# Two slots per round in a two-layer graph attention kernel on one core

**Trace summary.** The page is one execution under the profiler, slowest core; times in us unless marked ns, Lnnn a source line. Parts: engine busy times, 40 slices in busy tenths (PEclk is TensorE's granted clock), DMA queues, the critical chain, the costliest instruction groups (busy, mean ns, idle before and its releaser), DMA issues.

```text
span 1726.0 us, 54554 instructions
## 1 busy us (share of the span) xinstructions
PE 1688.3 (98%) x22528; PEld 1342.0 (78%) x22528; DVE 1287.3 (75%) x1736; ACT 482.3 (28%) x657; POOL 693.0 (40%) x784
## 2 busy tenths in 40 slices
PE   7999999999999999999999999999999999999996
PEld 5777777787777777777777777777777777777874
DVE  3787787787778777777877777777777777777775
ACT  4222222222222222223332222222222222222221
POOL 2333443443443343345463433343343334334334
PEclk9999999999999999999999999999999999999998
DMA  6244444434443444445544333333333333333333
GB/s 197 75 119 123 129 116 124 132 112 120 121 129 116 125 129 113 119 129 174 150 130 110 101 97 102 107 98 99 106 105 95 103 104 101 100 105 105 78 96 87
DMA packets 151155, 197.67 MB, mean 115 GB/s; under 512 B 27536, under 2 KB 68496, under 8 KB 150928
## 3 DMA queue, kind: packets, MB, share of 16 engines
q1 hardware_dynamic: 150928, 194.17, 40.1%
HBM read 76.62 MB, written 50.33 MB: 74 GB/s over the span
## 4 chain that ended last, share of the span: by engine, by line
PE 94%; DVE 2%; POOL 1%; issue 1%; ACT 1%; DMA 0%; SPq 0%; POOLq 0%; DVEq 0%
PE ps_qk L410 15%; PE ps_qk L411 13%; PE ps_qk L412 13%; PE ps_zy L410 7%; PE ps_zy L412 7%; PE ps_zy L411 7%; PE ps_v L410 7%; PE ps_v L412 7%; PE ps_v L411 7%; PE ps_s L433 6%; PE ps_zy L509 6%; DMA x_in<-x_t 0%; DVE row_sum L638 0%; DVE e_s L633 0%; DVE row_max L629 0%
## 5 line engine op out<-in xcount | busy, mean ns | idle before, releaser
L764 POOL TENSOR_TENSOR e_s<-e_s,row_inv 128x1024 f32<-128x1024 f32 x128 | 243.8, 1905 | 866.5 <-DVE row_inv L642 866.5
L410 PE MATMUL ps_qk<-xt_h,wqk_l 128*128 128x512 f32 x1008 | 412.7, 409 | 13.4 <-DVE xt_l L651 10.8
L411 PE MATMUL ps_qk<-xt_l,wqk_h 128*128 128x512 f32 x1008 | 399.5, 396 | 0.0
L412 PE MATMUL ps_qk<-xt_h,wqk_h 128*128 128x512 f32 x1008 | 399.0, 396 | 0.0
L700 DVE TENSOR_TENSOR v_s<-ps_v,b_v 128x512 f32<-128x512 f32 x128 | 88.5, 691 | 249.8 <-PE ps_v L412 249.8
L410 PEld LDWEIGHTS ps_qk<-xt_h,wqk_l 128*128 128x128 f32 x1008 | 189.5, 188 | 69.3 <-DVE xt_l L651 10.8
L638 DVE TENSOR_REDUCE row_sum<-e_s 128x16 f32<-128x1024 f32 x128 | 156.1, 1219 | 102.3 <-ACT e_s L539 102.3
L412 PEld LDWEIGHTS ps_qk<-xt_h,wqk_h 128*128 128x128 f32 x1008 | 189.9, 188 | 45.6
L411 PEld LDWEIGHTS ps_qk<-xt_l,wqk_h 128*128 128x128 f32 x1008 | 189.9, 188 | 40.4
L410 PE MATMUL ps_zy<-wp_h,y_l 128*128 128x512 f32 x512 | 206.4, 403 | 13.6 <-DVE y_l L743 11.0
L412 PE MATMUL ps_zy<-wp_h,y_h 128*128 128x512 f32 x512 | 205.9, 402 | 0.0
(11 more groups left out here) (49 smaller groups left out, 2101.6 us busy)
## 6 DMA issues: line engine op xcount, KB each, us to landing
p_t<-t_p SPq DMA_DIRECT2D x1024, 64.0 KB, 2.0
x_in<-x_t SPq DMA_DIRECT2D x64, 256.0 KB, 3.1
x_res<-x SPq DMA_DIRECT2D x64, 256.0 KB, 2.9
hidden<-z_out SPq DMA_DIRECT2D x64, 256.0 KB, 2.2
hidden_t<-z_t SPq DMA_DIRECT2D x64, 256.0 KB, 3.1
x_in<-hidden_t SPq DMA_DIRECT2D x256, 64.0 KB, 2.2
x_res<-hidden SPq DMA_DIRECT2D x64, 256.0 KB, 2.8
out<-z_out SPq DMA_DIRECT2D x64, 256.0 KB, 2.2
```

Of the source, the lines that this page charges most:

```text
L410: nc.tensor.matmul(ps, lhs_l(t), rhs_h(t), start=(t == 0), stop=False)
L411: nc.tensor.matmul(ps, lhs_h(t), rhs_l(t), start=False, stop=False)
L412: last = nc.tensor.matmul(ps, lhs_h(t), rhs_h(t), start=False, stop=(t == KT - 1))
L764: nc.gpsimd.tensor_tensor(e, e, row_inv[:].unsqueeze(2).to_broadcast([P, H, NODES]), ALU.mult).then_inc(normed, 1)
```

**Timings so far.**

| | before |
|---|---|
| median of 3 runs | 1729.36 us |
| the profiled execution's own time | 1727.82 us |
| its span in the profile | 1726.0 us |
| TensorE matmul busy | 1688.3 us (98%) |
| VectorE busy | 1287.3 us (75%) |
| GpSimd busy | 693.0 us (40%) |
| ScalarE busy | 482.3 us (28%) |
| share of TensorE in the chain that ended last | 94% |
| mean granted TensorE clock | 0.993 |

**Task.**

```python
qkv = (x @ Wqkv + bqkv).reshape(b, n, 3, h, dh)
qkv = jnp.transpose(qkv, (2, 0, 3, 1, 4))
q, k, v = (qkv[0], qkv[1], qkv[2])
mask = adj + jnp.eye(n, dtype=adj.dtype) > 0
scores = jnp.einsum('bhnd,bhmd->bhnm', q, k) * scale
scores = jnp.where(mask[None, None], scores, jnp.finfo(scores.dtype).min)
attn = jax.nn.softmax(scores, axis=-1)
y = jnp.einsum('bhnm,bhmd->bhnd', attn, v)
y = jnp.transpose(y, (0, 2, 1, 3)).reshape(b, n, e)
return y @ Wproj + bproj
...
x = _layernorm(x + _L0_gnn_ref(x, ...), axis=-1)
x = _layernorm(x + _L1_gnn_ref(x, ...), axis=-1)
```

**Patch.** One round now does two slots on every engine. TensorE does the scores of both slots, then the mixing of both, then eight dense tiles: two for queries and keys, two for values, two projections, two for queries and keys. The tiles alternate between two PSUM banks, `ps_d[0]` and `ps_d[1]`, and ScalarE empties all of them; it also copies the values and the projections to SBUF, GpSimd adds the values' bias, and VectorE adds the residual from SBUF. Scores and mixing of both slots have PSUM of their own. The small softmax and layer norm buffers are doubled, and the shuffle of the attention weights moves both slots with eight DMAs.

```diff
-QKA = [[3], [5], [7], [TILES + 1]]
-QKB = [[4], [6], [TILES], [TILES + 2]]
+QKA = [[6, 7], [TILES + 2, TILES + 3]]
+QKB = [[TILES, TILES + 1], [TILES + 4, TILES + 5]]
...
-        ps_qk = pb("ps_qk", [P, TOK])
-        ps_v = pb("ps_v", [P, E])
-        ps_zy = pb("ps_zy", [P, 2, E])
+        ps_d = [pb(f"ps_d{b}", [P, E]) for b in range(2)]
+        ps_y = pb("ps_y", [P, 2, BOTH, KT, NODES])
...
+                dense(ps_d[t % 2][:],
...
+                if s.has(BOTH):
+                    if s.p == GROUP - BOTH:
+                        pe.wait_ge(qk_kept, s.tiles(TILES - 1))
+                    pe.wait_ge(masked, s.count(BOTH))
+                    pe.sem_inc(passed, 1)
+                    scores(s, BOTH)
+                pe.wait_ge(v_kept, s.count(BOTH))
+                pe.wait_ge(shuffled, s.both(1, MOVES))
+                pe.wait_ge(yl_kept, s.count(0) + YL_CREDIT)
+                pe.sem_inc(passed, 1)
+                mix(0)
+                mix(1).then_inc(pv_done, 1)
+
+                if tiles_early:
+                    for t in early:
...
+                        pe.wait_ge(qk_kept, s.tiles(t - 2))
+                        qk_tile(t, par)
...
+                    for plus in range(BOTH):
+                        if tiles_early:
+                            pe.wait_ge(qk_kept, s.tiles(early[plus]))
+                        else:
+                            pe.wait_ge(z_copied, s.count(plus - 1))
+                        values(s, plus + BOTH)
...
+                for plus in range(BOTH):
+                    pe.wait_ge(yl_kept, s.count(plus + 1) + YL_CREDIT)
+                    if s.has(BOTH):
+                        pe.wait_ge(v_copied, s.count(plus + BOTH + 1))
+                    else:
+                        pe.wait_ge(z_copied, s.count(plus - 1))
+                    project(s, plus)
+
+                if tiles_late:
+                    for i, t in enumerate(late):
...
+                        pe.wait_ge(z_copied, s.count(i + 1))
+                        qk_tile(t, par)
...
+            def copy_v(s, plus):
+                b = plus % 2
+                act.wait_ge(v_done, s.count(plus + 1))
+                nc.scalar.copy(v_s[b][:], ps_d[b][:]).then_inc(v_copied, 1)
+
+            def copy_z(s, plus):
+                b = plus % 2
+                act.wait_ge(proj_done, s.count(plus + 1))
+                act.wait_ge(stored[b], s.ring(plus - 2, 2, 1))
+                if s.layer + 1 < LAYERS:
+                    act.wait_ge(zt_ready, s.count(plus + 1))
+                nc.scalar.copy(z_s[b][:], ps_d[b][:]).then_inc(z_copied, 1)
...
+                act.wait_ge(pv_done, s.both(1))
+                for i in range(BOTH):
+                    nc.scalar.copy(by_graph(y_h[i]), ps_y[:, :, i, :, :]).then_inc(yh_kept, 1)
+                for i, t in enumerate(early):
+                    if tiles_early:
+                        keep_qk(t, par, s.pair(s.tile_pair(t))[0], s.tiles(t))
+                    if s.has(BOTH):
+                        exp(s, BOTH + i)
...
+                for plus in range(BOTH, 2 * BOTH):
+                    if s.has(plus):
+                        copy_v(s, plus)
+                    if s.has(XA + plus - BOTH):
+                        next_xh(s, XA + plus - BOTH)
...
+                for plus in range(BOTH):
+                    copy_z(s, plus)
...
+                if tiles_late:
+                    for t in late:
+                        keep_qk(t, par, s.pair(s.tile_pair(t))[0], s.tiles(t))
...
+            def shift_both(s, plus):
+                for i in range(BOTH):
+                    add_mask(i)
+                    find_max(i, s.count(plus + i + 1))
+                    subtract_max(i, s.count(plus, SOFTMAX_STEPS) + i + 1)
...
+            def sum_both(s, plus):
+                for i in range(BOTH):
+                    dve.wait_ge(exp_done, s.count(plus + i + 1))
+                    sum_rows(i)
+                    invert_sum(i, s.count(plus, SOFTMAX_STEPS) + BOTH + i + 1)
...
+            def slots(s):
+                if s.has(BOTH):
+                    dve.wait_ge(t_ready, s.both(1, HALVES))
+                    dve.wait_ge(s_done, s.both(2))
+                    shift_both(s, BOTH)
+                    sum_both(s, BOTH)
+                dve.wait_ge(yh_kept, s.count(BOTH))
+                for i in range(BOTH):
+                    nc.vector.tensor_tensor(by_graph(y_l[i]), ps_y[:, :, i, :, :], by_graph(y_h[i]).bitcast(FP32),
+                                            ALU.subtract).then_inc(yl_kept, 1)
+                if s.has(BOTH):
+                    dve.wait_ge(shuffled, s.both(1, MOVES))
+                    transpose_both(s, BOTH)
...
+                for plus in range(BOTH):
+                    add_residual(s, plus)
+                    moments(s, plus)
+                if s.layer + 1 < LAYERS:
+                    for plus in range(BOTH):
+                        dve.wait_ge(out_ready, s.count(plus + 1) + OUT_CREDIT)
+                        dve.wait_ge(t_stored[plus], s.ring(plus, 2))
+                        nc.vector.transpose(z_t[plus][:], z_out[plus][:]).then_inc(zt_ready, 1)
...
+            def add_v_bias(s, plus):
+                b = plus % 2
+                pool.wait_ge(v_copied, s.count(plus + 1))
+                nc.gpsimd.tensor_tensor(v_s[b][:], v_s[b][:], b_v[:, s.pair(plus)[0], :], ALU.add).then_inc(v_kept, 1)
...
+                if s.has(BOTH):
+                    for plus in range(BOTH, 2 * BOTH):
+                        normalise(s, plus)
+                    for plus in range(BOTH, 2 * BOTH):
+                        add_v_bias(s, plus)
```

More of the change, by code:

```diff
@@ L139, in gnn_kernel @@
         zt_ready = sem("zt_ready")
-        t_stored = sem("t_stored")
+        t_stored = [sem(f"t_stored{b}") for b in range(2)]
         stored = [sem(f"stored{b}") for b in range(2)]
@@ L209, in count, with both @@
                 return self.j * (UNROLL * each) + each * (self.layer * PAIRS + self.k + plus)
+            def both(self, plus=0, each=1):
+                return self.j * (UNROLL // BOTH * each) + each * ((self.layer * PAIRS + self.k) // BOTH + plus)
             def ring(self, plus, size, more=0):
@@ L245, in pair, with run_slots, switch @@
                 return self.layer, self.j * (UNROLL * P) + (self.k + plus) * P
-        def run_slots(eng, slot, between=None, loops=LOOPS, peel=0):
+        def run_slots(eng, slots, between=None):
             for layer in range(LAYERS):
[L251 to L259, removed]
+                with eng.Fori(0, LOOPS - 1) as j:
+                    for k in range(0, UNROLL, BOTH):
+                        slots(Slot(layer, j, k))
+                for j in range(LOOPS - 1, PAIRS // UNROLL):
+                    for k in range(0, UNROLL, BOTH):
+                        slots(Slot(layer, j, k))
                 if between is not None and layer + 1 < LAYERS:
                     between(layer + 1)
[L263 to L269, removed]
+        def switch(s, j, k):
+            return s.fixed and s.layer + 1 < LAYERS and s.j == j and s.k == k
         def by_graph(y):
@@ L300, in _ @@
             sp.sem_inc(stored[1], LOADED)
+            for b in range(2):
+                sp.sem_inc(t_stored[b], LOADED)
             load_w(0, K0)
@@ L331, in _, with shuffle @@
                 load_x(0, m * P, m % 4)
-            def shuffle():
+            def shuffle(mh):
                 for b in range(2):
                     for nh in range(HALVES):
[L336 to L342, removed]
+                        r_n, r_m = Q * (HALVES * b + nh), Q * (HALVES * b + mh)
+                        sp.dma_start(p_t[r_m:r_m + Q, nh, :, :, :], t_p[r_n:r_n + Q, mh, :, :, :]
+                                     ).then_inc(shuffled, LOADED)
@@ L343, in store, with next_x @@
+            for mh in range(HALVES):
+                sp.wait_ge(t_ready, mh + 1)
+                shuffle(mh)
+            def next_x(s, plus):
+                sp.wait_ge(xt_kept, s.count(plus - 3))
                 sp.sem_inc(passed, 1)
                 layer, row = s.pair(plus)
[L345 to L349, removed]
@@ L351, in slot, with outputs @@
-            def slot(s):
-                switch = s.fixed and s.j == LOOPS and s.layer + 1 < LAYERS
-                if switch and s.k == 0:
+                if layer > 0:
+                    sp.wait_ge(t_stored[plus % 2], s.ring(plus - PAIRS, 2, 1))
+                    sp.sem_inc(passed, 1)
+                load_x(layer, row, (s.k + plus) % 4)
+            def outputs(s, plus):
+                b = (s.k + plus) % 2
+                layer, row = s.pair(plus)
+                sp.wait_ge(out_ready, s.count(plus + 1) + OUT_CREDIT)
+                sp.sem_inc(passed, 1)
+                sp.dma_start(targets[layer][bass.ds(row, P), :], z_out[b][:]).then_inc(stored[b], LOADED)
+                if s.has(plus + BOTH):
+                    next_layer, next_row = s.pair(plus + BOTH)
```

(204 more changed lines are left out.)

311 lines of the change are left out of this document (101 added, 210 removed).

**Estimate beforehand.** TensorE, busy 98% of the span, was taken as the bound; 64 rounds saving 0.39 us each give 25 us, counted as 22 us, with filling and draining unchanged: 1707 us, range 1690 to 1733 us.

**Outcome.** New time over old: 1.130, so slower.

The changed kernel takes 1952.72 us in the median (1951.36 to 1957.67 us, 4 runs), against 1728.59 us for the kernel before in the same series. The ratio is 1.130, with a 95% interval of 1.128 to 1.133: 224 us slower, where 22 us faster was forecast. The profiled execution took 1951.36 us and its span is 1949.0 us.

What follows compares the result with a forecast made beforehand.

Steps and rivals of the forecast that it cites:

- The matmuls are all still done; the round of two slots pays these switches once instead of twice.: On TensorE, switching into scores costs 0.21 us and into the next dense tile 0.18 us; two slots pay this once.
- The forecast's only doubt on issue: Some of the 0.39 us may be issue, which a burst of 128 pays in full; so 22 us was counted.
- The saving by fewer switches: On TensorE around scores and mixing: if all is a price per switch, 64 rounds save 64 x 0.39 = 25 us.
- The new waits stay hidden: VectorE's softmax work fits TensorE's 12.7 us between scores and first projection; ScalarE empties a bank during the next 2.8 us tile.
- the margin of about 1 us: Left of TensorE's 12.7 us after VectorE's 10.5 us and about 1 us for second exponential and inverses.
- The strongest way to be slower: VectorE's round, softmax to transpose, outgrows TensorE's 25.8 us; 64 rounds wait 1 us, about 1771 us; slower overall had 0.13.

Runs made afterwards that it cites:

- run 256: Not a run's label: the 256 short matmuls in a row per slot when the kernel before had its scores issued three times; that kernel took 2277.50 us.

**Why the prediction was wrong.**

The main cause, outright: the two slots' scores and mixing made one run of 256 short matmuls, 512 instructions with their weight loads, and TensorE ran out of instructions inside it nearly every round. The profile after shows 182.4 us of TensorE idle time that nothing but "issue" ended, against 0.9 us in the whole kernel before, and 70 of its 73 waits ended 1.2 to 1.7 us after a block of instructions had landed. The half clock behind most of the breaks costs the rest. With two dense tiles put between scores and mixing, and nothing else changed but the order in which ScalarE empties the tiles and `y`, the time went from 1952.72 back to 1731.79 us.

- **"The matmuls are all still done; the round of two slots pays these switches once instead of twice."** This is the step that failed. It priced a run of 256 by the spread of starts in runs of 64 (0.68 and 0.63 us), as if the instructions behind it were always at hand. The forecast's only doubt on issue was that part of the 0.39 us may not be saved, and the only loss it allowed was another engine holding TensorE up; it had no term by which a longer run costs more than its parts. The runs showed 182.4 us of such idle time. Tripling the score matmuls of the old kernel, which makes its run 256 long, cost 371 us more than the matmuls themselves.
- **The saving by fewer switches, 0.39 us a round, 25 us in all.** Right in size, but only where the run is cut in two. Once the breaks were out, a round took 25.77 us against 2 x 13.08 = 26.16 us: 0.39 us less. The version with the tiles between and long matmuls on either side of the loop's jump took 1694.07 us, 34 us less than the kernel before. Of the 9 us beyond the 25, about 6 are single slots of the kernel before that took longer than 13.08 us (8.8 us in sum, 4.3 of them in one slot where the layer changes, against 2.4 us of longer rounds in that version); the rest is open.
- **The new waits stay hidden.** Right. TensorE waited for ScalarE's emptying for 0.8 us in the whole kernel, and for the low parts from VectorE for 2.6 us. The changed kernel is a mild test of the margin of about 1 us, as its rounds last 30 us; but in the version that took 1694.07 us, with rounds of 25.77 us, the low parts cost 2.7 us.
- **The strongest way to be slower, VectorE's round outgrowing TensorE's.** It did not happen: VectorE waited 227.9 us for the scores, and still 198.7 us in the version that took 1694.07 us. The kernel did become slower, by a way that was not named.

Where the 258 us lie between the changed kernel (span 1949.0 us) and the version that took 1694.07 us (span 1691.5 us): TensorE's issue idle time is 182.4 - 11.1 = 171 us of it, and its busy time 1744.7 - 1659.4 = 85 us, the same matmuls at a lower clock (0.938 against 0.994). The two make 256 us.

That the supply comes in blocks of 256 instructions is read from the breaks and from the packets: in the round behind a jump two breaks lay 256 recorded instructions apart, from round to round the break moved by a fixed 26 matmuls, which makes 768 recorded instructions, three blocks, from one to the next, and 32768 added instructions came in 128 more packets. The Trainium skill, "Runtime: NRT & Kernel Launch", section "Instruction fetch mechanics", states that instructions are refilled in blocks of 256 and that crossing a block is mostly hidden; the trace agrees with the block, by those 256, and not with the hiding in a run of 512 short instructions, as TensorE then idled for 2.5 us in the mean. The same section states that a taken branch whose target lies outside the two blocks at hand waits until the target's block is fetched; the trace agrees, as the taken jump itself lasted 3.3 to 5.2 us in every version of this kernel. It left TensorE idle for 4.4 to 5.1 us where 128 short matmuls stood right before it and for about 0.3 us at most where 24 dense matmuls stood on both sides.

Still open: how much of a break the transfers make. With all steady transfers but the shuffle cut to one row the breaks stayed, 1.8 us instead of 2.5 us long in the mean, and the time of the single run was 1875.00 us. What the shuffle adds is not shown.

**What to carry to other kernels.**

Short instructions in a row are limited by the supply of instructions as well as by the engine: before putting two runs of short matmuls together, count the instructions in the run, weight loads included. Here runs of 256 instructions went through and runs of 512 broke off; nothing between was tried. If a run is that long, keep long matmuls between its halves. A break inside a run of one engine, in which no semaphore is waited for and whose place moves by a fixed count from round to round, is the mark of it; a packet on the instruction queue that lands shortly before the break ends confirms it. Put a loop's jump between long matmuls too: the same order of instructions took 1731.79, 1759.66 or 1694.07 us by where the jump fell.

**What the runs showed of the hardware that was not expected.**

- A run of 128 short matmuls and their weight loads went through in 1.5 to 1.6 us without a break when at least 24 long matmuls stood on either side and no jump lay right before it; a run of 256 broke off, for 2.5 us in the mean, at the second block boundary in it. It went on 1.2 to 1.7 us after the block's packet of 16384 bytes had landed.
- Most breaks cost twice: the granted clock fell to 0.50 behind them and stayed there into the dense tiles, whose starts were 0.43 us apart instead of 0.23 us. Behind one of 2.52 us it did not fall.
- A loop's jump back with short matmuls right behind or right before it left TensorE idle for 1.7 to 5.1 us; between dense tiles it cost nearly nothing. The taken jump was no shorter there (3.7 to 4.4 us), but 16 or 17 long matmuls started meanwhile.
